# Slot table cleared from GpSimd's queue, batch 0's projections in steps 59 and 60, an earlier flag, strip warm-up, and expert counts by doubling

**Profile.** One profiled execution on the slowest core, in us unless ns is written; L12 is line 12 of the kernel. 1 busy time (PEld: TensorE's weight loads), 2 busy tenths in 40 slices (PEclk: granted clock), 3 DMA queues, 4 the chain that ended last, 5 costly groups with the idle time before them and its releaser, 6 DMA issues.

```text
span 338.2 us, 13857 instructions
## 1 busy us (share of the span) xinstructions
PE 321.5 (95%) x5571; PEld 170.3 (50%) x5571; DVE 238.2 (70%) x662; ACT 296.3 (88%) x530; POOL 205.9 (61%) x271
## 2 busy tenths in 40 slices
PE   4997989998999999999999999999999999999995
PEld 4675434333333365556555655455546555555443
DVE  7997678787389438983499637993398727993384
ACT  1895697999999999999999988999989998999990
POOL 8577600677776256667676764467735776668192
PEclk9997899999999999999999999999999999999999
DMA  6478499744256645655454834455552736520354
GB/s 177 93 220 257 142 199 162 233 134 155 88 137 190 112 131 152 149 162 125 136 128 140 189 104 112 128 119 168 106 167 86 167 117 151 158 60 19 103 165 125
DMA packets 71597, 47.90 MB, mean 142 GB/s; under 512 B 31238, under 2 KB 65350, under 8 KB 71515
## 3 DMA queue, kind: packets, MB, share of 16 engines
q1 hardware_dynamic: 67993, 41.33, 49.0%
q0 software_dynamic: 2272, 4.69, 4.0%
q10 hardware_dynamic: 1266, 0.98, 1.3%
HBM read 35.19 MB, written 11.98 MB: 139 GB/s over the span
## 4 chain that ended last, share of the span: by engine, by line
PE 71%; ACT 16%; DVE 9%; issue 2%; DMA 1%; ACTq 0%; DVEq 0%
PE ps L1575 24%; PE ps L1461 23%; ACT probs L878 13%; PE ps L1509 10%; PE ps L1522 5%; DVE ps L1059 4%; PE ps L1348 4%; ACT probs L882 2%; DVE xn_row L939 1%; PE ps L1542 1%; DVE toep L996 1%; DMA const_f<-in_consts 1%; PE ps L1354 1%; DVE absmax L1002 1%; PE ps L1525 1%
## 5 line engine op out<-in xcount | busy, mean ns | idle before, releaser
L878 ACT ACTIVATE probs<-ps 128x512 f32<-128x512 f32 x384 | 200.9, 616 | 16.2 <-DVE ps L1059 11.7
L1575 PE MATMUL ps<-q_aug,k_aug 128*32 128x512 bf16 x2048 | 151.8, 381 | 1.4 <-ACT probs L882 0.6
L1461 PE MATMUL ps<-probs,v_aug 128*32 128x512 f32 x1008 | 130.7, 594 | 4.9 <-ACT probs L878 4.9
L1575 PEld LDWEIGHTS ps<-q_aug,k_aug 128*32 128x32 bf16 x2048 | 52.5, 96 | 100.9 <-ACT probs L878 52.1
L1059 DVE SCALAR_TENSOR_TENSOR ps<-ps,ndelta,toep 128x256 f32<-128x256 f32 (+2 forms) x160 | 74.3, 513 | 27.9 <-PE ps L1575 26.3
L1059 DVE SCALAR_TENSOR_TENSOR ps<-ps,toep 128x384 f32<-128x384 f32 (+2 forms) x160 | 64.0, 449 | 19.0 <-PE ps L1575 16.5
L882 ACT ACTIVATE probs<-ps 128x1024 f32<-128x1024 f32 x64 | 62.8, 1032 | 6.7 <-PE ps L1575 6.7
L738 POOL TENSOR_TENSOR gated<-gv_sb 128x256 f32<-128x256 f32 x39 | 28.5, 731 | 48.8 <-DVE gv_sb L1201 48.1
L706 POOL DMA_INDIRECT xslot_dram<-xn_row,slot x32 | 31.3, 978 | 31.6 <-DMA xslot_dram<-free_rows 21.5
L712 POOL DMA_INDIRECT y_dram<-ytok,meta x39 | 39.2, 1006 | 14.6 <-DVE ytok L1212 9.1
L1461 PEld LDWEIGHTS ps<-probs,v_aug 128*32 128x32 f32 x1008 | 29.4, 110 | 31.7 <-ACT probs L878 11.6
(11 more groups left out here) (145 smaller groups left out, 227.6 us busy)
## 6 DMA issues: line engine op xcount, KB each, us to landing
w_ring<-in_w_t SPq DMA_DIRECT2D x39, 256.0 KB, 3.2
w_ring<-in_w_t SPq DMA_DIRECT2D x39, 128.0 KB, 2.6
q_aug<-parts_dram SPq DMA_DIRECT2D x144, 32.0 KB
k_aug<-parts_dram SPq DMA_DIRECT2D x45, 96.0 KB
toep<-ext_dram SPq DMA_DIRECT2D x4, 768.0 KB, 6.6
parts_dram<-room SPq DMA_DIRECT2D x8, 384.0 KB, 3.5
xslot_dram<-free_rows SPq DMA_DIRECT2D x4, 650.0 KB, 13.2
room<-xslot_dram SPq DMA_DIRECT2D x36, 64.0 KB
```

The lines of the kernel that those rows point to most:

```text
L878: act.activation(p[:, j2 * CHUNK:(j2 + 1) * CHUNK], ps[:, bank + j2, :], ACT.Exp, scale=QSCALE).then_inc(probs_ready, 1)
L1461: last = mm(ps[32 * h:32 * h + VROW, PV_BANKS[c], :], v_aug[:, b * BLOCKS + j, at:at + VROW], probs[:, (g % 2) * HG + h, j2 * CHUNK:(j2 + ...
L1575: last = mm(ps[strip:strip + 32, score_bank(it, g, h) + j2, :], k_aug[:, h, j * P + strip:j * P + strip + 32], q_aug[:, h, c * CHUNK:(c + ...
```

**Old kernel.**

- measured, three runs: 341.90, 341.81, 339.52 us; median 341.81
- the profiled execution: 339.98 us, its span 338.2 us
- busy: PE 95%, ACT 88%, DVE 70%, POOL 61% of the span
- chain that ended last: PE 71%, ACT 16%, DVE 9%, issue 2%
- granted TensorE clock: mean 0.66 from 30 to 40 us, 1.00 from 0 to 30 and from 40 to 320 us
- mean exponential: 616 ns for 512 columns, 1,032 ns for 1,024
- clear of the slot table: 4 transfers of 650 KB, median 13.2 us to landing

**Computes.**

```python
xn = layernorm(x)                                  # x: (2, 1024, 128) f32
q, k, v = split(xn @ W_qkv + b_qkv)                # 16 heads of 8
scores = q k^T / sqrt(8) + rel_bias[clip(i - j + 128, 0, 256)]
attn = softmax(scores) @ v;  a = attn @ W_out + b_out
gout = xn @ Wg.T;  topv, topi = top_k(gout, 2);  w = softmax(topv)   # 8 experts
h = silu(xn @ W1[e].T + b1[e]) * (xn @ W2[e].T + b2[e])              # 256 wide
f = sum over the two experts of w * (h @ W3[e].T + b3[e])
out = x + a + f
```

**Patch.** Five parts. The slot table is cleared by four transfers from GpSimd's queue, after it has added the output bias, instead of from SyncE's. The tiles take steps 18 to 56 without gaps; batch 0's output projections and their additions go to steps 59 and 60, with bank 7 for their result, and these two steps get three score pairs. VectorE compares the bound of batch 0 ahead of the split of chunk 2 and sets the flag ahead of the search for the largest logits; ScalarE saves both late chunks before it rounds their rests. The warm-up matmuls between the first scores use four strips of 32 columns. The counts of earlier tiles, by expert, are summed on VectorE by doubling, so that one matmul on them takes the place of fifteen.

```diff
--- before.py
+++ after.py
@@ -82,10 +82,10 @@
 BIASES = GV + D
 ETILES = (TOK * TOPK + EXPERTS * (P - 1)) // P
 DRAIN = 2
-TILE_STEPS = [s for s in range(18, 59) if s not in (37, 45)]
+TILE_STEPS = [*range(18, 57)]
 TURN = {(NHG, 3): 0, (NHG, 4): 1}
-PROJECT = {(NHG, 5): 0, (NHG + 1, 5): 1}
-ADD = {(NHG, 5): 0, (NHG + 1, 5): 1}
+PROJECT = {(ITERS - 1, 3): 0, (ITERS - 1, 4): 1}
+ADD = {(ITERS - 1, 3): 0, (ITERS - 1, 4): 1}
 SCATTER = {5: [(0, 0, 8), (0, 8, 9)], 6: [(0, 9, 12)], 7: [(0, 12, 15)], 8: [(0, 15, 16), (1, 0, 3)], 9: [(1, 3, 5)],
            10: [(1, 5, 8), (1, 8, 9)], 11: [(1, 9, 12)], 12: [(1, 12, 16)]}
 Y_ORDER = [*range(NCH - HALVES, NCH), *range(NCH - HALVES)]
@@ -96,12 +96,10 @@
 RING = 4
 X_SLOTS = -(-ETILES // RING) * RING
 XCOLS = D + 2
-WIDE_STEPS = [0, 1, 2, 7, 8, 9, 10, 12, 13, 14, 15, 16, 17, 61, 62, 63]
+WIDE_STEPS = [0, 1, 2, 7, 8, 9, 10, 12, 13, 14, 15, 16, 17, 59, 60, 61, 62, 63]
 GROUP = 4
 METAS = 3 * GROUP
 W3S = 2 * RING
-
-CHUNK_STEPS = [it * GROUPS + g for it, g in PROJECT]
 
 assert GROUPS % RING == 0 and HALVES == 2
 assert len(TILE_STEPS) == ETILES and TILE_STEPS[-1] + DRAIN <= ITERS * GROUPS - PAIRS
@@ -249,6 +247,7 @@
         onehot = sb("onehot", [P, TOPK, TILES, EXPERTS])
         mask = sb("mask", [P, TILES, EXPERTS], BF16)
         count_b = sb("count_b", [P, EXPERTS], BF16)
+        earlier = [sb(f"earlier{i}", [P, TILES, EXPERTS], BF16) for i in range(2)]
         cmp = sb("cmp", [P, TILES * EXPERTS])
         pairs = sb("pairs", [P, EXPERTS, EXPERTS])
         cmp_e = sb("cmp_e", [1, ETILES, EXPERTS])
@@ -309,7 +308,7 @@
         TILE_BANK, GV_BANK = 5, 6
         SUM_BANKS, SUM_COL, WARM_BANKS, LOGIT_BANKS = (2, 7), (0, 2 * P), (3, 7), (7, 4)
         RANK_BANK, V_BANKS = 5, (2, 3, 5, 6)
-        PROJ_BANKS = 6, 6, 4, 5, 6
+        PROJ_BANKS = 7, 7, 4, 5, 6
 
         ps_y, ps_b12 = ps[:, TILE_BANK, P:2 * P], ps[:, TILE_BANK, 0:GV // P * ETILES]
 
@@ -339,6 +338,7 @@
 
         logit_ready, logit_saved, wdiff_ready, wexp_ready = (
             sem("logit_ready"), sem("logit_saved"), sem("wdiff_ready"), sem("wexp_ready"))
+        earlier_clear = sem("earlier_clear")
         mask_ready, rank_ready, slots_ready, experts_ready = (
             sem("mask_ready"), sem("rank_ready"), sem("slots_ready"), sem("experts_ready"))
         hot_ready, b12_ready, b12_saved = sem("hot_ready"), sem("b12_ready"), sem("b12_saved")
@@ -410,12 +410,6 @@
             sp.dma_start(ext_dram, ext).then_inc(ext_stored, 16)
             with nc.allow_non_contiguous_dma(reason="16 numbers"):
                 sp.dma_start(ndelta_dram, fardelta[:, 1:2]).then_inc(ext_stored, 16)
-
-            def clear_slots(r):
-
-                sp.dma_start(xslot_dram.rearrange("(a r p) d -> r p a d", r=RING, p=P)[r],
-                             free_rows[:, r:r + 1, :].broadcast_to([P, X_SLOTS // RING, XCOLS])).then_inc(slots_clear, 16)
-
             sp.wait_ge(ext_stored, 32)
 
             def load_toep(h0, h1, done):
@@ -498,9 +492,6 @@
 
             sp.wait_ge(b3_ready, 4)
             sp.dma_start(b3_dram.rearrange("a e f -> e a f"), b3_p[:]).then_inc(b3_stored, 16)
-            sp.wait_ge(zeros_ready, 1)
-            for r in range(RING):
-                clear_slots(r)
             load_toep(HG, 2 * HG, ld_toep_rest[1])
 
             def next_rows(it, g):
@@ -626,6 +617,8 @@
             link(pool.tensor_tensor(fardelta_b[:, 2:3], fardelta[:, 2:3], fardelta_b[:, 1:2], ALU.subtract))
             pool.tensor_copy(fardelta[:, 3:3 + PARTS], fardelta_b[:]).then_inc(delta_ready, 1)
             pool.memset(onec[:], 1.0).then_inc(ones_ready, 1)
+            for i in range(2):
+                pool.memset(earlier[i][:, 0:1], 0.0).then_inc(earlier_clear, 1)
             pool.memset(ones[:], 1.0).then_inc(ones_ready, 1)
 
             pool.iota(xn_row[:].bitcast(I32)[:, :, D], pattern=[[P, TILES]], base=0, channel_multiplier=1).then_inc(ids_ready, 1)
@@ -687,6 +680,10 @@
                 xs = x_sb[:, CT * n:CT * (n + 1), :]
                 pool.tensor_tensor(xs, xs, bo_sb[:].unsqueeze(1).broadcast_to([P, CT, D]), ALU.add).then_inc(xb_ready, 1)
 
+            pool.wait_ge(zeros_ready, 1)
+            for r in range(RING):
+                pool.dma_start(xslot_dram.rearrange("(a r p) d -> r p a d", r=RING, p=P)[r],
+                               free_rows[:, r:r + 1, :].broadcast_to([P, X_SLOTS // RING, XCOLS])).then_inc(slots_clear, 16)
             pool.wait_ge(slots_clear, 16 * RING)
             pool.wait_ge(slots_ready, 1)
             pool.wait_ge(weights_ready, 1)
@@ -850,6 +847,7 @@
             load_k(act, 0, 0)
             for n in (2, 3):
                 save_qk(n)
+            for n in (2, 3):
                 save_mid(n)
 
             act.wait_ge(const_stored, 16)
@@ -966,14 +964,21 @@
 
             def route():
 
+                dve.wait_ge(earlier_clear, 2)
                 dve.tensor_tensor(tmp_s[:], top8[:, :, 1], top8[:, :, 0], ALU.subtract).then_inc(wdiff_ready, 1)
                 link(dve.tensor_copy(topf[:], topi[:, :, 0:TOPK]))
                 iota_e = iota[:, 0:EXPERTS].unsqueeze(1).broadcast_to([P, TILES, EXPERTS])
                 for k in range(TOPK):
                     last = dve.tensor_tensor(onehot[:, k, :, :], iota_e, topf[:, :, k:k + 1].broadcast_to([P, TILES, EXPERTS]), ALU.is_equal)
                 link(last)
+                dve.tensor_tensor(earlier[0][:, 1:TILES], onehot[:, 0, 0:TILES - 1, :], onehot[:, 1, 0:TILES - 1, :], ALU.add)
                 link(dve.tensor_tensor(mask[:], onehot[:, 0, :, :], onehot[:, 1, :, :], ALU.add))
-                link(dve.tensor_reduce(ntiles[:], mask[:].rearrange("p t e -> p e t"), AX, ALU.add))
+                dve.tensor_reduce(ntiles[:], mask[:].rearrange("p t e -> p e t"), AX, ALU.add)
+                for i, n in enumerate((1, 2, 4, 8)):
+                    src, dst = earlier[i % 2], earlier[(i + 1) % 2]
+                    if n > 2:
+                        dve.tensor_copy(dst[:, n // 2:n], src[:, n // 2:n])
+                    link(dve.tensor_tensor(dst[:, n:TILES], src[:, n:TILES], src[:, 0:TILES - n], ALU.add))
 
                 dve.tensor_copy(count_b[:], ntiles[:]).then_inc(mask_ready, 1)
 
@@ -1031,10 +1036,10 @@
             weigh_bound(0)
             save_logits(0)
             bias_room()
+            compare_bound(0)
             split(2)
-            compare_bound(0)
+            set_flag(0)
             largest(0)
-            set_flag(0)
             split(3)
 
             def weigh():
@@ -1347,6 +1352,11 @@
                 for _ in range(n):
                     mm(ps[:, bank, 0:P], ident, ident, start=True, stop=True)
 
+            def keep_strips_warm(bank):
+
+                for strip in range(0, P, 32):
+                    mm(ps[strip:strip + 32, bank, 0:P], ident[:, strip:strip + 32], ident, start=True, stop=True, tile_position=(0, strip))
+
             def router_logits(b):
 
                 for t in range(BLOCKS):
@@ -1436,10 +1446,7 @@
                 pe.wait_ge(before_ready, 1)
                 flat = mask[:].rearrange("p t e -> p (t e)")
                 mm(ps[:, GV_BANK, 0:TILES * EXPERTS], before[:], flat, start=True, stop=False)
-                for t in range(1, TILES):
-
-                    mm(ps[:, GV_BANK, t * EXPERTS:TILES * EXPERTS], ones[:], flat[:, 0:(TILES - t) * EXPERTS], start=False,
-                       stop=(t == TILES - 1))
+                mm(ps[:, GV_BANK, 0:TILES * EXPERTS], ones[:], earlier[0][:].rearrange("p t e -> p (t e)"), start=False, stop=True)
                 mm(ps[:, RANK_BANK, 0:EXPERTS], ones[:], count_b[:], start=True, stop=True).then_inc(rank_ready, 1)
 
             def attend(it, g, j2):
@@ -1449,6 +1456,8 @@
                     pe.wait_ge(probs_ready, it * BANKS + (g + 1) * 2 * HG)
                     if g == 0 and it == 0:
                         pe.wait_ge(logit_saved, BATCH)
+                    if (it, g) == (ITERS - 1, PAIRS):
+                        pe.wait_ge(out_ready, HALVES)
                     if g == 0 and it % NHG == 0:
                         pe.wait_ge(v_placed, (it // NHG + 1) * BLOCKS)
                     if jp == 0 and it > 0:
@@ -1500,10 +1509,6 @@
                 if m >= 1:
 
                     pe.wait_ge(gv_saved, m)
-                for k in range(HALVES):
-                    if TILE_STEPS[m] == CHUNK_STEPS[k] + 1:
-
-                        pe.wait_ge(out_ready, k + 1)
                 for f in range(GV // P):
                     for strip in range(0, P, 32):
                         last = mm(ps[strip:strip + 32, GV_BANK, f * P:(f + 1) * P], w12_ring[:, r, f * P + strip:f * P + strip + 32],
@@ -1532,7 +1537,7 @@
 
                     pe.wait_ge(out_ready, 2 if k > HALVES - 1 else 1)
                 if k < HALVES:
-                    pe.wait_ge(gv_saved, TILE_STEPS.index(CHUNK_STEPS[k] - 1) + 1)
+                    pe.wait_ge(pv_saved, (ITERS - 1) * HALVES)
                 if k == HALVES:
```

(2 more changed lines are left out.)

**Predicted.** TensorE and ScalarE were taken to share the limit, 95% and 88% of the span busy, so gains come only where one waits. The sum was 341 - 2.6 (start) + 0.4 (routing) - 1.3 (end) = 337.5 us, range 334 to 343.

**Effect.** Change in run time: -0.8%.

The changed kernel takes 337.19 us (median of 20 runs, 335.86 to 340.68); the kernel before takes 340.20 us (20 runs, 338.29 to 342.43). The ratio is 0.992, 95% interval 0.9898 to 0.9941: about 2.7 us less by the ratio, 3.0 between the medians. The profiled executions took 339.98 us before and 336.22 us after, with spans of 338.2 and 334.1 us; the one after is 1 us faster than its median, so the traces show more gain than the times do. The time lies 0.3 us from the predicted 337.5, but terms of the sum missed, in opposite directions: the start gave more, the end less, and the clear, put at nothing, cost 0.94 us.

What follows compares the result with a forecast made beforehand.

Steps and rivals of the forecast that it cites:

- the start: Up to the first scores and exponentials: earlier flag, faster clock and strips bring them 1.5 to 3.5 us earlier, 2.6 taken.
- the end: Last steps: steps 57 to 60 and earlier output loads and adds together gain 1.3 us.
- the clear, put at nothing: Slot-table clear on GpSimd: reached at about 39.4 us, needed by 60.90, so up to 21 us cost nothing.
- some tenths on the warm-up: Start: with less idle time ahead, perhaps full clock, saving some tenths of a us on the warm-up.
- The clock's share: Second router logits: with less idle time ahead of them, perhaps at full clock, another 1 us gained on them.
- The named way to slower: Clear on GpSimd: descriptors at the scatter's pace, 39 us instead of 21, late first expert tiles, about 347 us; slower 0.16.
- Routing: Ahead of the count: fifteen matmuls become one, DVE gets seven more small operations; about 0.4 us lost.
- the 1.1 forecast: Steps 57 and 58: losing the first half of an expert tile, they fall to about 4.3 us, 1.1 us less.
- trade one 32-matmul group for another: Steps 59 and 60: one 32-matmul group replaces another, and three score pairs make them a little looser.
- The 0.2 us for the outputs: End: output loads and adds start two steps earlier, gaining 0.2 us at most.
- the 341 the sum began with: Whole kernel: 341 us was the time before the change from which the forecast's terms were counted.
- A gain of over 1%: Whole kernel: faster by over 1% was given chance 0.50, within 1% 0.34, slower 0.16.

Runs made afterwards that it cites:

- start alone: The kernel before with only comparison and flag moved ahead on VectorE, ScalarE's saves reordered and strip warm-up; 336.69 us, ratio 0.9904 (0.9867 to 0.9942).

**Why the prediction was right in the sum and wrong in its terms.**

The main cause of the measured gain is the earlier flag, with the full clock that TensorE keeps behind it. With nothing but the comparison and the flag moved ahead on VectorE, and ScalarE's saves reordered, the old kernel took 336.81 us, a ratio of 0.9886 (0.9859 to 0.9914), against 0.992 (0.9898 to 0.9941) for the whole change. With the end of the change undone and all else kept it took 337.15 us, against 337.19 with it. The reordering of the saves was not run without the flag's, so their shares are not shown apart.

**The start: right mechanism, too small a size.** The prediction had the second router logits 1.2 us earlier by the order and 1 us shorter by the clock, some tenths on the warm-up, and 2.6 us in all for scores and exponentials. In the traces the logits started at 28.23 us instead of 29.68 and took 1.95 us instead of 3.18, the first scores came at 30.88 instead of 34.27, and the wide exponentials of step 3 (of the 64 attention steps) at 44.82 instead of 49.47: 4.65 us. So the logits account for 2.68 us, the warm-up ahead of the scores for 0.71, and what comes between the first scores and step 3 for 1.26.

Two things were left out. One is what VectorE's small operations cost where they stood. Before, the two last ones of the comparison, on 16 numbers each, took 0.98 and 1.08 us, while GpSimd's two 512-column subtractions filled the stretch from 27.23 to 29.50 us; the comparison ended with the second. Moved ahead, the same two took 0.22 and 0.35 us, beside GpSimd's shorter additions. The subtractions themselves started only at 28.99 us, as ScalarE's reordered saves feed them later. VectorE before, GpSimd before, VectorE after, GpSimd after:

```profile
27.42 0.98 DVE L1015 TENSOR_TENSOR okc<-okc 16x1 f32<-16x1 f32 x1
28.43 1.08 DVE L1016 TENSOR_TENSOR okc<-okc 16x1 f32<-16x1 f32 x1
```

```profile
27.23 2.27 POOL L646 TENSOR_TENSOR room<-toep,room 128x512 bf16<-128x512 f32 x2
```

```profile
26.25 0.22 DVE L1020 TENSOR_TENSOR okc<-okc 16x1 f32<-16x1 f32 x1
26.50 0.35 DVE L1021 TENSOR_TENSOR okc<-okc 16x1 f32<-16x1 f32 x1
```

```profile
25.63 1.62 POOL L647 TENSOR_TENSOR v_aug<-v_aug,bv_sb 128x128 f32<-128x128 f32 x4
```

The Trainium skill, page "SBUF — State Buffer", section "SBUF: two separate sides", states that VectorE operations with two SBUF inputs and GpSimd operations that read SBUF take turns at a shared port pair for the whole instruction. By that rule, the traces agree: before, each of the two small operations ends with one of GpSimd's, 1.1 us apart, while the one just ahead of them, which reads PSUM and SBUF, took 0.14 us at 27.24 us beside the same subtraction; after, they end 0.4 us apart, as GpSimd's additions do. No run kept the order and moved GpSimd's work away, so this is a reading of the traces, not a test.

The comparison ended at 26.85 us instead of 29.51, 2.66 us earlier, but the logits moved by only 1.45: TensorE was in its own projection until 27.6 us, and the logits then waited 0.45 us for VectorE's split, which now comes behind the comparison.

The other is the strips. With two full warm-up matmuls between the heads' scores ScalarE stopped for 0.89 us after its second exponential, before the change and with the flag's order alone; with strips the stop is gone. It adds to the lead in step 3, but to no time that was measured: 336.69 us for order and strips, 336.81 for the order alone.

**The clock's share, as forecast.** TensorE idled for 2 us ahead of the count of heads before; the windows of the traces give the granted clock after it. Before:

```profile
30.00:35.00 5.00, 5.00 (x29) 4.18 (x28) 1.55 (x4) 1.26 (x2) 3.30 (x5) 0.51 0.77 236
35.00:40.00 5.00, 5.00 (x43) 2.77 (x40) 3.69 (x9) 3.33 (x6) 4.40 (x4) 0.80 0.37 113
```

After:

```profile
30.00:35.00 5.00, 5.00 (x68) 3.20 (x71) 3.52 (x9) 3.74 (x8) 4.96 (x7) 0.66 0.71 218
```

The columns are the stretch and its length, the busy time of PE, PEld, DVE, ACT and POOL, then the granted clock, the DMA share and GB/s. 0.51 is nearly all at the lower level, 1.2 GHz. In the changed kernel the logits ended at 30.18 us, and it is the heads' scores from 31.78 us on that took up to 1.08 us in place of 0.6. With the old order kept and eight warm-up matmuls put into the idle time, the logits took 1.95 us and the kernel 338.86 us, a ratio of 0.9959 (0.9932 to 0.9985): 1.4 us of time by the clock alone, with an interval from 0.5 to 2.3 us.

**The clear: "costs nothing" was wrong.** The prediction took the old end of the clear, 60.9 us, as slack. It was that only on the old timetable. The start moved by 4.5 us; the first scatter moved from 60.90 to 60.23 us, since the four transfers, issued by GpSimd in 4.1 us from 38.96 us, landed only at 60. Thirty-two scatters at 1.3 us each and the token load followed, so the first expert tile (tile 0, in step 18) waited 2.15 us for its tokens, and the lead fell from 4.46 to 3.52 us. That this chain was the price was tested: with the transfers issued 5 us earlier the first scatter started at 55.60 us, the stop in step 18 went, and the stretch from step 5 to tile 0 was 1.0 us shorter. The kernel was still slower, 342.79 us, as the transfers then held up a load of queries that step 4 needs: its last part took 12.77 us to land, and ScalarE stopped for 8.51 us.

With the clear back on SyncE's queue and all else of the change kept, the time was 338.42 us, ratio 0.9936 (0.9906 to 0.9967). So the move may be worth about 1 us: it frees SyncE to load the next four heads' table at 41.55 us instead of 49.39 and the last of their keys at 58.76 instead of 61.11, and with the clear on SyncE's queue TensorE waited 2.09 us for these keys in step 8. The intervals overlap, and the worth stays open.

The named way to slower, descriptors written at the scatter's pace so that the clear takes 39 us, did not come: 1,280 rows took GpSimd about 1 us a transfer, as long as a scatter of 128.

**Routing: right in sign, a third of the size.** 0.4 us were forecast as lost to the doubling; the lead went from 4.65 us in step 3 to 4.51 in step 4, so 0.14 us, while TensorE waited 0.51 us for the counts and saved 0.43 us on them. ScalarE's idle time between the wide exponentials of steps 3 and 4 bears this out: 0.96 us in the four traces without the doubling, 1.09 us in the changed kernel and the two others that had it and were not stopped there by a load.

**The end: 1.3 us forecast, 0.46 found.** Steps 57 and 58, which lose half a tile's work, gave 0.86 us of the 1.1 forecast: from step 56's `expert_in` to the first wide exponential of step 59 it was 12.64 us before (297.24 to 309.88) and 11.78 after (293.66 to 305.44). The step that failed is that 59 and 60 "trade one 32-matmul group for another" and get a little looser. What they gave up was not 32 matmuls but a tile's second half, 16 matmuls in 0.62 us and 4 in 0.24 (rows at 313.64 and 314.08 us before); the projection's 32 take 1.06. The two steps took 8.50 us together (305.44 to 313.94) instead of 8.10 (309.88 to 317.98), in spite of the third pair of score banks. The 0.2 us for the outputs did not come: from there to the end of the span it is 20.2 us in both. In the medians the end is not seen at all, 337.15 us without it, but they could not show half a microsecond.

That the time came out 0.3 us from the forecast is luck. In the two traces the terms, start, routing, clear and end, add up to 4.65 - 0.14 - 0.94 + 0.46 = 4.0 us, of the 4.1 by which the spans differ, where 3.5 were forecast: a start 2 us larger met a loss of 0.94 us at tile 0, an end 0.8 us smaller and a cheaper routing. These terms alone put the time 0.5 us below the forecast, and the time before, 340.2 us over 20 runs instead of the 341 the sum began with, puts it 0.8 us lower still; the median of the changed kernel lies 1 us above the execution these terms were read from, and 0.3 us is what is left. A gain of over 1% was called the likeliest; 0.8% was measured.

**What to carry to other kernels.**

Work that every engine waits for goes first on the engine that makes it, and a small operation is priced by what runs beside it, not by its size: here the flag's last two operations took 2.06 us in one place and 0.57 in another. When a start is pulled forward, look for the chains that do not move with it, DMA first: a wait that ended in slack on the old timetable becomes the path. Before a transfer is moved ahead, list the loads already in flight in the stretch it moves to.

**What the runs showed of the hardware that was not expected.**

A plain transfer of 1,280 rows of 520 bytes costs GpSimd about as much issuing time (4.11 us for four) as an indirect one of 128 rows (0.97 us each). On SyncE's queue the same four held the queue for 7.17 us before and 8.04 us in the changed kernel with the clear put back.

TensorE's clock is not settled by the order of the work alone. The same instructions between 26 and 40 us were run at a granted clock of 1.00 throughout in one execution (start alone: first head group's scores 0.60 to 0.71 us) and at 0.66 from 30 to 35 us in another (whole change: up to 1.08 us); step 3 differed by 0.6 us between them. What decides it was not found.

The loads behind the clear were slowed as if in one line with it, although they stood on another engine's queue. The Trainium skill, page "DMA: Bandwidth & Descriptors", section "Queues, rings and completion order", states that each DMA engine takes turns between the queues it has work for, a packet at a time. The trace agrees that an own queue gives no priority: the queries' last load took 12.77 us to land next to the clear, and the nine issues ahead of it 7.75 us in place of 3.17, with nothing changed but the moment at which GpSimd issued the clear.
